# Folded projection weights, statistics instead of normed rows, and a reordered front before attention

## The edit

The weights of the two projection steps are multiplied together on the chip (`fold`), so queries, keys and values come from `xnT` in one step each; head 0, the only one that the rope turns, is computed apart for four chunks at a time (`first_heads`, `rotate_head`). The bias of the values goes into that of the output. The table of rows holds raw `x` and two statistics of a token; an expert's rows are normed after the gather (`norm_rows`), and are turned a quarter into the second product. `x + xn` is made by ScalarE. The first two chunks are projected in the norm stage, five carry the probes (6, 5, 5, 5, 5), the last comes with the ranks. Of each sum, ScalarE makes the first bf16 part, VectorE the remainder and the second, GpSimd the third. Core of the diff:

```diff
-            norm_chunk(c): both norms of a chunk, base and rows from xn
+            # VectorE
+            def normalise(c):
+                dve.wait_ge(s["rstd_done"], c + 1)
...
+                for t in range(TPC):
+                    last = nc.vector.tensor_scalar(xn[:, c % 2, t, :], xs[:, c, t, :], mv[:, c, t, 0:1], rstd[:, c, 0, t:t + 1],
+                                                   ALU.subtract, ALU.mult)
+                last.then_inc(s["xn_done"], 1)
...
+            def remainders(c, o):
+                n, cc = 3 * c + o, c % 2
+                dve.wait_ge(s["hi_done"], 2 * c + o + 1)
...
+                for eo in range(2):
+                    last = nc.vector.scalar_tensor_tensor(out=rest[:, cc, o, eo, :], in0=PS[:, 4 + n % 2 * 2 + eo, :], scalar=(b_q, b_k)[o][eo],
+                                                          in1=parts[:, cc, o, eo, 0, :], op0=ALU.add, op1=ALU.subtract)
+            def middle_parts(c, o):
+                nc.vector.tensor_copy(parts[:, c % 2, o, :, 1, :], rest[:, c % 2, o, :, :]).then_inc(s["mid_done"], 1)
+            def rotate_head(n):
+                dve.wait_ge(s["h0_ready"], n + 1)
+                (four operations of 128 x 512 from the three banks and tables, then four that split into three parts)
...
+            statistics(0), statistics(1), normalise(0), sum_weights(), statistics(2), normalise(1),
+            fold_weights(), statistics(3), normalise(2), spread_bias(), statistics(4), normalise(3),
+            remainders(0, 0), middle_parts(0, 0), statistics(5), normalise(4), remainders(0, 1), ...
+            for c in range(2, NCH - 1):
+                for n in range(PROBES[c]):
+                    probe_next(probed + n + 1)
+                    if n == 1:
+                        remainders(c, 0)
+                    if n == 2:
+                        middle_parts(c, 0)
+                    if n == 3:
+                        remainders(c, 1)
+                    if n == 4:
+                        middle_parts(c, 1)
+                probed += PROBES[c]
+                if c == 4:
+                    rotate_head(0)
...
             nc.vector.tensor_tensor(out=pos, in0=rank, in1=gt, op=ALU.mult).then_inc(s["pos_ready"], 1)
-            for o in range(2):
-                combine(NCH - 2, 0, o)
+            rotate_head(1)
             dve.wait_ge(s["pos_turned"], 1)
...
+            def norm_rows(e, h, cc):
+                dve.wait_ge(s[f"got_in{cc}"], h * 64 + 64)
+                for sl in range(4):
+                    last = nc.vector.tensor_scalar(got[:, cc, sl, 0:D], got[:, cc, sl, 0:D], got[:, cc, sl, D + E:D + E + 1],
+                                                   got[:, cc, sl, D + E + 1:ROW], ALU.subtract, ALU.mult)
+                last.then_inc(s["y_done"], 1)
+            # ScalarE, behind the last logits
+            copy_logits(7)
+            add_base(0)
+            add_base(1)
             act.wait_ge(s["s_in"], 16)
             nc.scalar.activation(scores[:, :], scores[:, :], ACT.Tanh).then_inc(s["tanh_done"], 1)
+            # SyncE
+            store_base(0)
+            store_base(1)
+            for o in range(2):
+                store_parts(1, o)
+            sp.wait_ge(s["lg_done"], NCH)
+            sp.dma_start(scores[:, :], logits.rearrange("e (r t) -> e r t", t=RUN)).then_inc(s["s_in"], 16)
+            # TensorE
+            turn_xn(0), turn_xn(1), gate_logits(0), fold(), turn_xn(2), gate_logits(1), queries_or_keys(0, 0, eo),
+            turn_xn(3), gate_logits(2), queries_or_keys(0, 1, eo), turn_xn(4), gate_logits(3), vals(0), ...
+            for c in range(2, NCH - 1):
+                for o in range(2):
+                    for eo in range(2):
+                        if c > 2 or o > 0:
+                            queries_or_keys(c, o, eo)
+                        probed += 1
+                        count(probed)
+                if c == 2:
+                    probed += 1
+                    count(probed)
                 vals(c)
+                probed += 1
+                count(probed)
+                if c == 3:
+                    first_heads(0)
...
                 for sl in range(4):
+                    if more and sl == 1:
+                        turn_rows(e + 1, h + cc, 1 - cc)
```

More of the change, by code:

```diff
@@ L51, in rope_tables @@
     r = (pos * theta[None, :].astype(np.float32)).astype(np.float32)
-    return np.cos(r).T.astype(np.float32), -np.sin(r).T.astype(np.float32), np.sin(r).T.astype(np.float32)
+    cos, sin = np.cos(r).T.astype(np.float32), np.sin(r).T.astype(np.float32)
+    assert (cos[LIVE:] == 1).all() and (sin[LIVE:] == 0).all()
+    own = np.repeat(cos[:LIVE], 2, 0)
+    other = np.stack([-sin[:LIVE], sin[:LIVE]], 1).reshape(HD, S)
+    return own, other
 def constants():
@@ L60, in constants @@
     parts = [np.eye(P), same, same & (i[:, None] < i[None, :]), np.tile(np.arange(LO), (P, 1)), i[:, None]]
-    return np.ascontiguousarray(np.concatenate([p.astype(np.float32) for p in parts] + list(rope_tables()), 1))
+    tables = [np.concatenate([np.tile(t[:, j % 2 * CH:(j % 2 + 1) * CH], (2, 1)) for j in range(4)]) for t in rope_tables()]
+    return np.ascontiguousarray(np.concatenate([p.astype(np.float32) for p in parts + tables], 1))
 class Chain:
@@ L202, in program @@
         after_xnT = at[0]
[L203 to L210, removed]
+        rest = view(2 * 2 * 2 * CH).rearrange("p (c o e t) -> p c o e t", c=2, o=2, e=2)
+        parts = view(2 * 2 * 3 * CH, BF16).rearrange("p (c o e r t) -> p c o e r t", c=2, o=2, e=2, r=3)
         at[0] = 0
@@ L330, in _ @@
[L330 to L334, removed]
@@ L337, in _, with load_x @@
[L337 to L351, removed]
+            def load_x(c):
+                sp.dma_start(xs[:, c, :, :], x_c[c, :, :, :]).then_inc(s[f"x_in{c}"], 16)
@@ new lines, in _ @@
+            load_x(0)
+            sp.dma_start(consts[:, 0:first], const[:, 0:first]).then_inc(s["const_in"], 16)
+            sp.dma_start(w_gate[:, :, :], gate.rearrange("(k p) e -> p k e", p=P)).then_inc(s["const_in"], 16)
+            load_x(1)
+            for dst, src in ((r_uq, wuq), (r_qr, wqr), (r_dq, wdq), (r_dkv, wdkv), (r_uk, wuk), (r_uv, wuv), (r_0k, w0k), (col[:, :], cols)):
+                sp.dma_start(dst, src).then_inc(s["raw_in"], 16)
+            sp.dma_start(r_kr, wkr.rearrange("(k p) m -> p k m", p=P)).then_inc(s["raw_in"], 16)
@@ new lines, in _ @@
+            sp.dma_start(r_0q, w0q).then_inc(s["raw_in"], 16)
+            sp.dma_start(r_k0, wk0.rearrange("(k p) m n -> p k m n", p=P)).then_inc(s["raw_in"], 16)
+            for c in range(2, NCH):
+                load_x(c)
+            for dst, src in ((consts[:, first:], const[:, first:]), (w_o[:, :, :], wo.rearrange("(k p) m -> p k m", p=P)),
+                             (b_o[:, :], bo.partition_broadcast(P))):
+                sp.dma_start(dst, src).then_inc(s["w_in"], 16)
+            for c in range(NCH):
+                sp.wait_ge(s[f"x_in{c}"], 16)
+                sp.dma_start(tab_c[c, :, :, :], xs[:, c, :, :]).then_inc(s["tab_out"], 16)
@@ L353, in load_expert, with store_h0 @@
+            def store_h0(n):
+                sp.wait_ge(s["h0_parts"], n + 1)
+                for j in range(4):
+                    c = n * 4 + j
+                    for o in range(2):
+                        lo = LO * j + HD * o
+                        sp.dma_start(qk[o, c // 2, :, 0:HD, c % 2 * CH:(c % 2 + 1) * CH].rearrange("r p t -> p r t"),
+                                     parts_h0[lo:lo + HD, :, :]).then_inc(s["h0_out"], 16)
             def load_expert(e, cc):
@@ new lines, in _ @@
+            store_base(1)
+            for o in range(2):
+                store_parts(1, o)
+            sp.wait_ge(s["lg_done"], NCH)
+            sp.dma_start(scores[:, :], logits.rearrange("e (r t) -> e r t", t=RUN)).then_inc(s["s_in"], 16)
+            for c in range(2, NCH):
+                store_base(c)
+                for o in range(2):
+                    store_parts(c, o)
+                if c == 2:
+                    sp.wait_ge(s["wcol_done"], 1)
+                    with nc.allow_non_contiguous_dma(reason="eight scores and two statistics of a token"):
+                        sp.dma_start(table[:, D:ROW].rearrange("(t p) e -> p t e", p=P), wtok[:, :, :]).then_inc(s["wcol_out"], 16)
+                if c == 4:
+                    store_h0(0)
@@ L400, in _ @@
+            sp.wait_ge(s["tab_out"], 16 * NCH)
+            for c in range(2):
+                sp.wait_ge(s[f"qk_out{c}"], 64)
+            sp.wait_ge(s["h0_out"], 128)
             load_qk(0, 0)
+            store_h0(1)
             sp.wait_ge(s["tok_ready"], 1)
+            for c in range(2):
+                sp.wait_ge(s[f"acc_out{c}"], 16 * (NCH // 2))
             load_expert(0, 0)
             load_biases(0, 0)
-            store_parts(NCH // 2 - 1, 0)
             load_expert(1, 1)
             load_biases(1, 1)
-            store_parts(NCH // 2 - 1, 1)
@@ L458, in _ @@
```

(282 more changed lines are left out.)

532 lines of the change are left out of this document (222 added, 310 removed).

## What the kernel has to compute

```python
xn = _layernorm(x)
x = x + attn(xn) + ffn(xn)                      # x: (4, 1024, 256)

def attn(x):                                    # 16 heads of 16
    ct_q  = x @ Wd_q + bd_q;   ct_kv = x @ Wd_kv + bd_kv          # 128 wide
    query = heads(ct_q @ Wu_q + bu_q) + heads(rope(ct_q @ Wq_r + bq_r))
    key   = heads(ct_kv @ Wu_k + bu_k) + heads(rope(x @ Wk_r + bk_r))
    value = heads(ct_kv @ Wu_v + bu_v)
    p = softmax(einsum('bhqd,bhkd->bhqk', query, key) / scale)
    return merge(einsum('bhqk,bhkd->bhqd', p, value)) @ Wo + bo

def ffn(x):                                     # 8 experts, each takes 512 of 4096 tokens
    scores = (tanh(xf @ gate_w.T) + 1) * 0.5
    vals, idx = top_k(scores.T, 512)
    y = layernorm(xf[idx]) * gamma + beta
    o = (gelu(y @ fc1 + b1) @ fc2 + b2) * vals
    return xf.at[idx].add(o)
```

## The kernel as it stood

| what | us |
|---|---|
| median of 3 runs (lowest to highest) | 1299.2 (1297.49 to 1303.6) |
| the profiled execution: its time, its span | 1295.98, 1294.2 |
| 0 to 57 us, the norm stage: PE busy, DVE, ACT, POOL | 30.33, 44.85, 27.12, 43.50 |
| 57 to 68 us, first projection, scores' transfer, lead probes: PE, DVE | 9.83, 3.72 |
| 68 to 162 us, six chunks with probes: PE, DVE, ACT, POOL | 89.64, 85.21, 29.77, 72.71 |
| 162 to 191 us, ranks and one-hots: PE, DVE | 18.89, 28.15 |
| 191 to 207 us, token lists: PE, granted clock | 15.19, 0.50 |
| 207 to 222 us, last projections, first gather: PE | 11.71 |
| 222 to 480 us, the experts: PE, DVE | 245.28, 74.74 |
| 480 to 1294 us, attention: PE, DVE, ACT | 778.29, 613.01, 550.68 |

### Profiler output for the unedited kernel

One profiled execution on the slowest core, in us unless ns is written; L12 is line 12 of the kernel. 1 busy time (PEld: TensorE's weight loads), 2 busy tenths in 40 slices (PEclk: granted clock), 3 DMA queues, 4 the chain that ended last, 5 costly groups with the idle time before them and its releaser, 6 DMA issues.

```text
span 1294.2 us, 18491 instructions
## 1 busy us (share of the span) xinstructions
PE 1199.2 (93%) x5974; PEld 496.3 (38%) x5974; DVE 858.9 (66%) x1261; ACT 672.9 (52%) x1221; POOL 285.5 (22%) x211
## 2 busy tenths in 40 slices
PE   4789968999999989999999999998999999999987
PEld 1244436666666652223223322223322233422213
DVE  7698983222222258888887788886788888688801
ACT  3523321211111117677676677775676776577784
POOL 6658875434444311001000001000000100001000
PEclk9899977999999999999999999999999999999999
DMA  8713343665533311203202205202034022011000
GB/s 261 236 34 106 105 98 105 186 163 148 149 100 100 82 17 17 50 14 70 50 14 37 62 23 83 39 14 52 2 82 71 14 50 51 1 34 34 1 2 33
DMA packets 78044, 90.23 MB, mean 70 GB/s; under 512 B 14344, under 2 KB 62472, under 8 KB 77832
## 3 DMA queue, kind: packets, MB, share of 16 engines
q1 hardware_dynamic: 71816, 80.63, 24.9%
q0 software_dynamic: 6144, 8.52, 3.5%
HBM read 59.11 MB, written 29.49 MB: 68 GB/s over the span
## 4 chain that ended last, share of the span: by engine, by line
PE 69%; DVE 11%; POOL 7%; issue 7%; DMA 3%; ACT 2%; DVEq 0%; SPq 0%; POOLq 0%; ACTq 0%
PE PS L1261 18%; PE PS L1174 17%; PE PS L1294 16%; PE PS L1237 7%; DVE marks L930 3%; POOL acc L588 3%; PE PS L1189 2%; PE PS L1222 2%; PE PS L1180 1%; ACT expP L715 1%; DVE qkbuf L834 1%; DMA arena<-table,idx 1%; DVE qkbuf L831 1%; PE PS L1153 1%; POOL arena L548 1%
## 5 line engine op out<-in xcount | busy, mean ns | idle before, releaser
L930 DVE TENSOR_REDUCE marks<-PS 128x1 f32<-128x1024 f32 (+1 forms) x512 | 604.6, 1218 | 194.0 <-PE PS L1174 107.3
L715 ACT ACTIVATE expP<-PS 128x512 f32<-128x512 f32 x1024 | 531.8, 602 | 261.5 <-PE PS L1294 258.8
L1261 PE MATMUL PS<-expP,Vg 128*17 128x512 f32 x2048 | 270.3, 600 | 0.1
L1294 PE MATMUL PS<-arena 99*128 99x512 bf16 x512 | 155.3, 380 | 6.8 <-ACT expP L715 6.2
L1174 PE MATMUL PS<-arena 96*128 96x512 bf16 x512 | 153.7, 381 | 5.9 <-DVE marks L930 5.9
L1294 PE MATMUL PS<-qkbuf 99*128 99x512 bf16 x512 | 155.7, 381 | 2.5 <-issue 1.6
L539 POOL COPY Vg<-V 128x544 f32 (+1 forms) x16 | 10.7, 710 | 630.1 <-PE PS L1261 630.1
L1174 PE MATMUL PS<-qkbuf 96*128 96x512 bf16 x448 | 134.8, 382 | 11.3 <-DVE marks L930 4.6
L685 ACT ACTIVATE arena<-PS,arena 128x512 f32<-128x512 f32 x64 | 43.9, 687 | 189.0 <-PE PS L1222 189.0
L1222 PE MATMUL PS<-arena,expP 128*128 128x512 f32 x256 | 120.7, 593 | 1.7 <-DVE arena L973 1.7
L1237 PE MATMUL PS<-expP,arena 128*128 128x256 f32 x512 | 113.1, 379 | 0.0
(11 more groups left out here) (135 smaller groups left out, 980.8 us busy)
## 6 DMA issues: line engine op xcount, KB each, us to landing
expP<-fc SPq DMA_DIRECT2D x16, 1024.0 KB, 6.5
qk<-arena SPq DMA_DIRECT2D x96, 128.0 KB, 2.3
qkbuf<-qk SPq DMA_DIRECT2D x112, 64.0 KB
arena<-qk SPq DMA_DIRECT2D x112, 64.0 KB
qkbuf<-x SPq DMA_DIRECT2D x8, 512.0 KB, 4.5
acc<-arena SPq DMA_DIRECT2D x8, 512.0 KB, 3.6
table<-arena SPq DMA_DIRECT2D x8, 512.0 KB, 4.0
arena<-acc SPq DMA_DIRECT2D x4, 1024.0 KB, 12.6
```

Of the source, the lines that this page charges most:

```text
L715: nc.scalar.activation(expP[:, p % RING * PAIRS_KT + i // G4, i % G4, :], PS[:, score_bank(g, tile), :], ACT.Exp, scale=SCALE).then_inc(s[ ...
L930: return nc.vector.tensor_reduce(nmax[:, which, n], PS[:, bank:bank + 2, :].rearrange("p b k -> p (b k)"), AX.X, ALU.max, negate=True)
L1261: ins = mm(PS[LO * j:LO * j + VW, PVB, :], Vg[:, g % 2, kt, j, :], expP[:, p % RING * PAIRS_KT + i // G4, j, :], start=kt == 0, stop=kt == ...
L1294: mm(PS[:, score_bank(g, tile), :], qkb[g][0:AUG, 1, j, kt * P:(kt + 1) * P], qkb[g][0:AUG, 0, j, half * 512:(half + 1) * 512], start=True ...
```

## A guess before measuring

The work ahead of the experts was taken as one chain, so only the first expert's start and the expert loop could move the end: 1299 + 20 (front later) - 9 (experts) = 1310 us, range 1290 to 1327.

## On the chip

Change in run time: +0.76%.

The changed kernel takes 1309.75 us (median of 4 runs, 1307.08 to 1310.83) against 1298.5 us: a ratio of 1.0076, 95% interval 1.0044 to 1.0107. The profiled execution spans 1309.0 us against 1294.2.

What follows compares the result with a forecast made beforehand.

Steps and rivals of the forecast that it cites:

- The norm stage and the scores' wait: Ahead of the probes: fold, two chunks' projections, base chunks and scores' transfer start the loop near 100 us, losing 32.
- The loop: Probe loop: five chunks near 14 us each plus the first heads take 80 us for 94, a gain of 14.
- The tail: Between probe loop and first expert: second half's rotation, about 6 us, and norming after the gather; a loss of 2.
- The experts: Expert loop: TensorE waits 15.6 us for gathered rows; turning them a quarter later returns about 9 us.
- The strongest way to the other side: Norm stage projections almost free, probes at 12 us a chunk: front breaks even, 1288 us; faster by over 0.5%: 0.18.

## Looking back

### Why the prediction was right, and which terms were not

The forecast was 1310 us, slower; measured were 1309.75. The sum came out, but by errors that offset each other: the loop returned 7.6 us more than its term and began 2 us earlier than reckoned, the experts and the tail together came out 13.1 us worse. The first expert began 16.3 us later, not 20. That the number was hit so closely is luck.

**The main cause.** The kernel is 0.8% slower because the first probe of the expert selection starts 30 us later (93.8 us instead of 63.6), and the shorter probe loop gives back only 21.6 us of that; the tail behind it adds 7.7 us and the experts return 1.6 (14.8 us in all between the two profiled executions, 11.25 between the medians). Of the 30 us, 21.3 are the norm stage, which now holds the fold and the projections of two chunks on TensorE (58.8 of 79 us busy, 30.3 of 57 before); 8.9 us are added between the last logits and the first probe, where two base chunks on ScalarE and six stores stand ahead of the scores' transfer in the issue order. The logits were ready at 79.0 and the transfer was issued at 87.2: SyncE waited until 82.9 for ScalarE's second base chunk, whose store stands ahead, and then issued five stores; the transfer landed 5.8 us after its issue, 4.4 where it went first. With only that order turned round, the transfer ahead of the stores and tanh ahead of the base chunks, the kernel took 1300.05 us, level with the kernel before (1299.72 in the same timing, ratio 1.0004): this order is worth 9.7 us, nearly the whole of the 11.25 us lost. It is not the only link that long. With head 0's separate products and rotation left out and the order kept, the kernel took 1291.09 us, 18.7 us less.

**The norm stage and the scores' wait** were forecast to move the start of the loop from 68 to 100 us, a loss of 32. The loop starts with the first probe at 93.8, a loss of 25.6 from 68.2, or of 30 from the old kernel's first probe at 63.6. The mechanism was right, and two sizes were off, in opposite ways. The norm stage ended at 78.4, not at 88: the forecast added eight chunks at 7 us to a first 23, but the first 23 already held the first chunk's logits (they ended at 22.6). The second chunk's gate product started 15.6 us after the first's, with the fold between, and the six others followed 6.9 us apart in the mean. From the last logits to the loop the forecast had 12 us, for two base chunks and the transfer; it took 15.4, as the six stores stood in SyncE's order as well and were not in the sum.

**The loop** was forecast to gain 14 us, and it gained 21.6. Five chunks with probes and head 0's first half took 76.1 us, 4 less than the 80 forecast, and the forecast left out the two lead probes ahead of the old loop (63.6 to 68.2), which the new loop holds as well. Without head 0's products and rotation the stretch took 62.7 us, so a chunk takes 12.5 us and not the 14 of the forecast, and head 0 takes 13.4 us, as against the 11 in the sum.

**The tail** was forecast to lose 2 us, and it lost 7.7. The rotation of the second half had been counted, at 6 us; its products, 7.03 us on the chain, had not. Leaving both out shortened the tail by 5.2 us, as the last chunk's values (6.5 us) then stood on the chain instead. By the anchors 4.2 us of the 7.7 lie ahead of the indices (50.3 us instead of 46.1), 2.7 between the indices and the first turn (14.1 instead of 11.4: the first four gathers landed after 7.5 us in the median where they took 4.8, and then the rows are normed), and 0.9 in the turn and what follows it, at half the clock.

**The experts** were forecast to return 9 us and returned 1.6. This is the step that failed, in the words of the prediction: "TensorE waits 15.6 us for gathered rows". The row says 15.6 us in 13 waits over seven turns, and it sums the weight loads' idle time (10.1 us, seven waits) and that of the matmuls (5.5 us, six waits of 0.65 to 1.10), two views of one wait. The timeline of the kernel before shows both at one turn:

```profile
334.69 0.86 PEld L1197 LDWEIGHTS PS<-consts,arena 128*128 128x128 f32 x8 [1.73 <-DMA arena<-table,idx]
334.70 1.09 PE L1197 MATMUL PS<-consts,arena 128*128 128x128 f32 x8 [1.02 <-DMA arena<-table,idx]
```

So there were 5.5 us to have, not 15.6. After the change four of the turns still wait, 0.36 to 0.45 us each, as in the first of these two cuts from the timeline of the changed kernel; three, as in the second, do not:

```profile
382.48 3.51 POOL L559 MEMSET arena<- 3x4096 bf16 x1
...
384.61 2.49 DVE L962 TENSOR_SCALAR arena<-arena 128x256 f32<-128x256 f32 x4
387.15 1.09 PE L1246 MATMUL PS<-consts,arena 128*128 128x128 f32 x8 [0.36 <-DVE arena L962]
...
448.27 1.38 DVE L962 TENSOR_SCALAR arena<-arena 128x256 f32<-128x256 f32 x4
450.39 1.04 PE L1246 MATMUL PS<-consts,arena 128*128 128x128 f32 x8
```

The norming takes 2.49 us beside GpSimd's memset and 1.38 us without it, where TensorE doesn't wait at all. From the end of the first expert's second product to that of the last the experts became 4.4 us shorter (224.9 us instead of 229.2). But the first expert lost about 3 us: its first product took 18.8 us to the start of the second (237.9 to 256.6) where the kernel before needed 15.8, as the clock's rows below show.

**The strongest way to the other side** was that two chunks of projections would fill TensorE's idle time in the norm stage almost free. They did not: TensorE's busy time in the stage grew by 28.4 us and the stage by 21.3, so 7 us went into idle time. The other half of that way, probes at 12 us a chunk, came near (12.5 without head 0). With the scores' transfer first and the second chunk's projections behind the last logits the kernel reached 1297.5 us, level with the kernel before and still above the 1288 that this way was to give.

### What to carry to other kernels

When work is moved ahead of a chain, give the data that the chain waits for the first place in every in-order stream it passes: here six stores and two base chunks ahead of one transfer of 128 KB cost 9.7 us, nearly as much as the whole change lost. Read a wait from the matmuls' row in the timeline, turn by turn, and not from a sum over the matmuls and their weight loads. And price an operation on the chain by leaving it out, not by its length: head 0's products and rotation were worth their full length in a tight loop (13.4 us for 11.2 on the chain) and less than half of it in a tail with other work behind them (5.2 for 12.3).

### What the runs showed of the hardware

**The clock after a gap.** The changed kernel, from the end of the lists on, and then the kernel before at the same place:

```profile
219.00:234.00 15.00, 0.33 (x8) 0.19 (x8) 2.12 (x7) 0.00 (x0) 8.08 (x9) 0.50 0.93 312
234.00:242.00 8.00, 6.05 (x14) 3.35 (x15) 1.63 (x3) 0.23 (x1) 0.00 (x0) 0.50 0.35 109
242.00:256.60 14.60, 14.60 (x37) 6.35 (x36) 3.67 (x3) 6.01 (x9) 0.00 (x0) 0.93 0.00 1
```

```profile
207.00:221.60 14.60, 11.33 (x36) 5.86 (x36) 8.55 (x13) 2.11 (x2) 11.99 (x8) 0.79 0.57 190
221.60:229.00 7.40, 7.38 (x18) 3.16 (x19) 1.22 (x1) 3.27 (x4) 6.94 (x5) 1.00 0.52 133
```

Behind 15 us in which TensorE was busy for 0.33 us, it ran at 0.50 of the clock (1.2 of 2.4 GHz) to 242 us; a group of four records of the first product took 3.78 us instead of 1.72. The kernel before kept it busy with late projections for 11.33 of 14.6 us and entered the experts at full clock. With the turn put ahead of the second product in every expert, TensorE was granted 0.86 to 0.90 of the clock in the 17 us behind each of four waits of 3.83 to 3.91 us, 1.00 behind two waits of 2.74 and 2.63 us, and 0.90 behind one of 2.70 us in the first expert, which had itself begun at the lower clock. The Trainium skill's page "TensorE: Matmul & The Clock Gate", section "Part 1: The HAM clock gate", names these two levels and says that idling lowers the clock. The trace agrees, 0.50 behind the idle stretch against 1.00 without it.

**GpSimd holds VectorE up.** The first of the four norming operations took 1.52 us in the expert shown above, beside a median of 0.41, and ended as the memset did (384.61 + 1.52 = 386.1, 382.48 + 3.51 = 386.0). At the four turns with a memset beside them the four operations took 2.49 to 2.57 us, elsewhere 1.37 or 1.38. The Trainium skill's page "SBUF — State Buffer", section "Who interferes with whom", says that in the modes in which VectorE uses two ports at once it shares a port pair with GpSimd, that whoever comes first holds the pair for its whole instruction, and that the other blocks. The trace agrees, with one operation that waits and three that run at their usual pace; that these operations ran in such a mode is not in the trace. With the second chunk's projections put behind the last logits it shows again: the scaling of the scores (L850) took 1.14 us, ending at 81.0 as GpSimd's subtraction did (78.73 + 2.13 = 80.9), where it took 0.29 us in the changed kernel.

**Issuing takes time.** The last three stores of parts ahead of the scores held SyncE's stream for 1.05, 1.10 and 1.04 us, the median of the 32 being 0.48, so 3.8 us (83.4 to 87.2) went before the scores' transfer was even issued, with its data ready since 79.0. Why these stores took twice the usual was not tried.
